# B loads ahead of C loads in SyncE's queue, and GpSimd's first softplus sum one product later

### What is the reference?

```python
# layer 0: x = x + involution(group_norm(x))
# layer 1: x = x + L1(group_norm(x)), and in L1, for each of 4 channel chunks of 64:
xz = x @ W_in.T                                  # DM=64 -> 2*DI=256
xc = silu(causal_conv(xc, W_conv) + b_conv)
x_dbl = xc @ W_xproj.T                           # RK=4, then B and C with NS=16 each
dt = softplus(x_dbl[..., :RK] @ W_dt.T + b_dt)
a = exp(dt[..., None] * A)                       # "decay"
bx = dt[..., None] * Bm[:, :, None, :] * xc[..., None]   # "drive"
def step(h, inp):
    a_t, b_t, c_t = inp
    h = a_t * h + b_t
    return (h, einsum('bdn,bn->bd', h, c_t))     # product with C, summed over NS
y = (ys + xc * D_par) * silu(z)                  # "gate"
# then W_outp, layernorm, fc1, gelu, fc2, skip, W_out, batch norm, silu
```

### What does the change do?

In SyncE's list each C load moves behind the B load of the following group of two steps; the last C load of a unit follows the first B load of the next unit, and one C load is added behind the last turn, so that the number of loads stays. The wait for B's slot and the one for C's slot keep their counts. In GpSimd's list the first of the two sums of the softplus (`relu_plus_e`, slots `F_X1` and `F_X1` + 1) stands after product 14 of a half in place of 13, and the second after 15 in place of 14. ScalarE's list keeps its order.

```diff
@@ -35,7 +35,7 @@
 DBANKS, DU_BANK, Y_BANK, W_BANK, V_BANK = 3, 3, 4, 5, 7
 
 F_Z, F_ZC, F_CONV, F_SILU, F_BC, F_BCC, F_DT, F_ABS, F_E, F_LN = 0, 1, 2, 7, 8, 9, 10, 11, 12, 14
-F_X1, F_X2, F_DTS = 13, 17, 19
+F_X1, F_X2, F_DTS = 14, 17, 19
 B_YZ, B_OUTP, B_YMC, B_YVAR, B_YRSTD, B_YN = LAG + 1, 9, 10, 11, 13, 15
 B_FC1, B_GELU, B_FC1L, B_FC2, B_XI, B_XK = 18, 20, 21, 24, 26, 29
 U_HAT, U_MEAN, U_SQ, U_VAR, U_RSTD, U_XG, U_XN, U_XN1 = 2, (3, 5), (4, 6), 7, 8, (11, 30), 13, 31
@@ -288,19 +288,25 @@
 
             sp.wait_ge(s_c, 1)
 
-            def load_bc(u, g):
+            def load_ring(u, g, w):
+                rep, loaded, used = ((brep, q_bload, q_drv), (crep, q_cload, q_prod))[w]
                 q = g * RGRP
                 j, c, n = q // NQ, q // NS % 2, q % NS
                 r = g % NGRP
-                if q % NQ == 0:
+                if q % NQ == 0 and w == 0:
                     sp.wait_ge(p_bcst, 16 * (2 * u + j + 1))
                     sp.sem_inc(q_turn, 1)
-                for rep, loaded, used, w in ((brep, q_bload, q_drv, 0), (crep, q_cload, q_prod, 1)):
-                    if not (isinstance(u, int) and u == 0 and q < RING):
-                        sp.wait_ge(used, u * (2 * NQ) + (q - RING + RGRP))
-                    sp.dma_start(rep[:, r * RGRP:(r + 1) * RGRP, :].rearrange("p r t -> p (r t)"),
-                                 bcd[j, c, w, n:n + RGRP, :].rearrange("(a r) t -> a (r t)", a=1).to_broadcast(
-                                     [P, RGRP * T])).then_inc(loaded[r], 16)
+                if not (isinstance(u, int) and u == 0 and q < RING):
+                    sp.wait_ge(used, u * (2 * NQ) + (q - RING + RGRP))
+                sp.dma_start(rep[:, r * RGRP:(r + 1) * RGRP, :].rearrange("p r t -> p (r t)"),
+                             bcd[j, c, w, n:n + RGRP, :].rearrange("(a r) t -> a (r t)", a=1).to_broadcast(
+                                 [P, RGRP * T])).then_inc(loaded[r], 16)
+
+            def load_b(u, g):
+                load_ring(u, g, 0)
+
+            def load_c(u, g):
+                load_ring(u, g, 1)
 
             def store_out(b, t, u):
                 sp.wait_ge(u_res, u * 16 + 16)
@@ -345,7 +351,12 @@
 
             def turn(b, t, v):
                 for g in range(whole):
-                    load_bc(v + 1, g)
+                    if g:
+                        load_b(v + 1, g)
+                        load_c(v + 1, g - 1)
+                    else:
+                        load_b(v + 1, 0)
+                        load_c(v, whole - 1)
                     beside(v + 1, g)
                     if g == late:
                         store_out(b, t, v)
@@ -355,7 +366,9 @@
             bc_store(0, 0)
             shift(0, 1)
             for g in range(whole):
-                load_bc(0, g)
+                load_b(0, g)
+                if g:
+                    load_c(0, g - 1)
                 beside(0, g)
             with sp.Fori(0, NB - 1) as b:
                 with sp.Fori(0, UPB) as t:
@@ -363,6 +376,7 @@
             with sp.Fori(0, UPB - 2) as t:
                 turn(NB - 1, t, sp.snap(t + (NB - 1) * UPB))
             turn(NB - 1, UPB - 2, NU - 2)
+            load_c(NU - 1, whole - 1)
             store_out(NB - 1, UPB - 1, NU - 1)
             sp.wait_ge(u_out, 16 * (NU + 1))
 
```

### What did one profiled run look like?

How to read it: one execution, slowest core, us unless ns; L and a number is a source line. 1 busy time by engine, 2 the same in 40 slices (tenths; PEclk the granted TensorE clock), 3 DMA queues, 4 the chain that set the end, 5 groups by cost and what they waited for, 6 DMA issues and landing times.

```text
span 17496.0 us, 198937 instructions
## 1 busy us (share of the span) xinstructions
PE 15152.8 (87%) x33842; PEld 5676.7 (32%) x33842; DVE 16748.0 (96%) x18597; ACT 12367.2 (71%) x16724; POOL 13684.8 (78%) x14673
## 2 busy tenths in 40 slices
PE   1776889999988989889888988899989998999888
PEld 0332333333333333333333333333333333333333
DVE  8887999999999999999999999999999999999999
ACT  0112777777777777777777777777777777777776
POOL 0001888888888888888888888888888888888887
PEclk9898888889888888998988899898898889888898
DMA  4333888888888888888888888888888888888887
GB/s 174 111 116 121 293 291 293 288 295 293 290 292 289 291 288 296 291 294 291 293 291 290 292 291 295 289 293 291 294 291 291 291 290 295 292 292 289 291 293 262
DMA packets 1353751, 4807.98 MB, mean 275 GB/s; under 512 B 157016, under 2 KB 157536, under 8 KB 1337312
## 3 DMA queue, kind: packets, MB, share of 16 engines
q1 hardware_dynamic: 1317856, 4673.21, 78.7%
q0 software_dynamic: 35840, 134.23, 3.0%
HBM read 4571.69 MB, written 167.77 MB: 271 GB/s over the span
## 4 chain that ended last, share of the span: by engine, by line
PE 26%; DVE 22%; issue 20%; POOL 16%; ACT 14%; DMA 1%; DVEq 1%; POOLq 0%; ACTq 0%; SPq 0%
POOL arena L419 13%; DVE arena L1123 12%; PE PS L877 12%; ACT arena L657 5%; DVE arena L1075 4%; PE PS L799 2%; PE PS L772 2%; PE PS L874 2%; DVE PS L1114 2%; ACT xn L559 1%; PE PS L847 1%; POOL rlu L425 1%; PE PS L854 1%; ACT vab L569 1%; PE PS L807 1%
## 5 line engine op out<-in xcount | busy, mean ns | idle before, releaser
L419 POOL TENSOR_TENSOR arena<-arena 128x512 f32<-128x512 f32 x8192 | 10550.8, 1292 | 1045.5 <-DVE arena L1123 996.6
L1123 DVE TENSOR_TENSOR_SCAN arena<-arena,init,PS 128x512 f32<-128x512 f32 x8192 | 10415.7, 1271 | 0.0
L877 PE MATMUL PS<-arena,ident 128*128 128x512 f32 x16384 | 8231.1, 639 | 3.5 <-POOL arena L419 3.2
L657 ACT ACTIVATE arena<-dt,aneg 128x512 f32<-128x512 f32 x8192 | 5457.4, 713 | 590.9 <-DVE arena L1123 568.5
L1114 DVE TENSOR_TENSOR PS<-arena,PS 128x512 f32<-128x512 f32 x8192 | 5547.0, 677 | 294.1 <-DMA arena<-bc_scratch 177.4
L877 PEld LDWEIGHTS PS<-arena,ident 128*128 128x128 f32 x16384 | 3216.7, 204 | 4877.0 <-issue 3771.0
L413 POOL TENSOR_TENSOR init<-arena,keepc 128x2 f32<-128x2 f32 x4096 | 777.8, 190 | 943.4 <-DVE arena L1123 941.9
L840 PE MATMUL PS<-yn,wfc 64*128 64x512 f32 x1536 | 759.2, 853 | 677.2 <-POOL yn L448 677.2
L393 POOL DMA_DIRECT2D x_scratch<-arena x64 | 48.4, 756 | 1587.5 <-DVEq L1079 1536.5
L753 PE MATMUL PS<-arena,dgw 128*128 128x512 f32 x2048 | 941.4, 620 | 322.4 <-DVE dgw L1061 177.7
L799 PE MATMUL PS<-xn,wconv 128*128 128x512 f32 x2048 | 990.1, 606 | 123.2 <-ACT vab L569 123.2
(11 more groups left out here) (159 smaller groups left out, 14419.4 us busy)
## 6 DMA issues: line engine op xcount, KB each, us to landing
arena<-bc_scratch SPq DMA_DIRECT2D x8192, 512.0 KB, 5.5
xn<-xn SPq DMA_DIRECT2D x512, 128.5 KB, 4.5
arena<-in_x SPq DMA_DIRECT2D x64, 1024.0 KB, 4.7
x_scratch<-arena POOLq DMA_DIRECT2D x64, 1024.0 KB, 4.6
xl<-x_scratch SPq DMA_DIRECT2D x128, 512.0 KB, 7.3
fin<-x_scratch POOLq DMA_DIRECT2D x128, 512.0 KB, 9.8
out_y<-fin SPq DMA_DIRECT2D x128, 512.0 KB, 6.1
arena<-in_x SPq DMA_DIRECT2D x48, 1152.0 KB, 5.0
```

Source lines behind the costliest of these rows:

```text
L419: pool.tensor_tensor(prod[:, r, :], hst[:, r, :], crep[:, q % RING, :], ALU.mult).then_inc(q_prod, 1)
L657: act.activation(decay[:, q % DEEP, :], dt[:, j, c * T:(c + 1) * T], ACT.Exp, scale=aneg[:, n:n + 1]).then_inc(q_exp, 1)
L877: pe.matmul(PS[:, Y_BANK, :], ident[:, :], prod[:, q % DEEP, :], start=False, stop=(n == NS - 1), skip_group_check=True).then_inc(q_sum, 1)
L1123: dve.tensor_tensor_scan(hst[:, q % DEEP, :], decay[:, q % DEEP, :], PS[:, drive_bank(q), :], init[:, q:q + 1], ALU.mult, ALU.add).then_in ...
```

### How long did it take before?

| what | value |
|---|---|
| median of 3 runs | 17482.93 us (17482.34 to 17488.95) |
| profiled execution | 17497.52 us, its span 17496.0 us |
| busy share DVE, PE, POOL, ACT | 96%, 87%, 78%, 71% |
| DMA read and written over the span | 271 GB/s |
| L1123 scan (DVE), x8192 | 10415.7 us, 1271 ns each |
| L1114 drive (DVE), x8192 | 5547.0 us, 677 ns each |
| L419 product (POOL), x8192 | 10550.8 us, 1292 ns each |
| L657 decay (ACT), x8192 | 5457.4 us, 713 ns each |

### What was predicted before the run?

The prediction took VectorE, 96% busy in the long unit loop, as setting the pace: 17483 - 177 (DRAM wait) + 30 (PE wait at the gate) = 17336, rounded up to 17340 us, range 17285 to 17430.

### Did it help?

About level: a run takes 0.16% less time than it did.

The kernel after takes 17457.78 us (median of 22 runs, 17456.47 to 17459.7) against 17483.87 us for the kernel before, timed beside it (22 runs, 17474.64 to 17510.37). The ratio is 0.9984, 95% interval 0.9978 to 0.999: faster, but by 26 us where 144 us were forecast, and above the top of the range, 17430 us. A gain of 0.16% is also the outcome "within 0.2%", to which the prediction gave a chance of 0.1.

The account below looks back on a forecast made before the run.

Parts of the forecast that it names:

- The B load goes ahead, and its wait goes: SyncE's load queue: B ahead of the preceding C load gains about 3.5 us more room; nearly all 177.4 us should go.
- What comes back: 30 us at the gate: VectorE's gate: arriving sooner, it waits longer for PE, dense with the output projection; 30 us allowed.
- GpSimd's backlog shrinks by up to 1.1 us in each unit, as a product fills its pause: GpSimd before its first softplus sum: one product fills the wait for ScalarE's exponential, so its backlog shrinks by up to 1.1 us.
- The prediction's way to a slower end: Late C delays GpSimd, whose later softplus sums hold ScalarE's logarithm: 128 us beyond the gain, about 17610 us; slower: chance 0.05.
- C is sent later and has still about 3 us: C loads, sent two steps later: 8.9 us ahead of GpSimd's product against 5.5 us to land, about 3 us left.

Follow-up runs that it names:

- the kernel with GpSimd stepping aside: Kernel after plus one wait: GpSimd does not begin product 29 of a unit before VectorE has made step 32's multiply; 17452.51 us.

### Why was the prediction wrong in size?

The prediction said: VectorE's wait for B rows from DRAM, 177.4 us, goes; 30 us come back as a longer wait for PE at the gate; 17340 us, a gain of about 144 us. Measured was 17457.78 us, a gain of 26 us. The direction was right and the size wrong: a gain of over 0.2% had a chance of 0.85, and it came to 0.16%.

- **The B load goes ahead, and its wait goes.** Right. The 177.4 us of VectorE waiting for the B and C rows are gone from the trace. The reorder of the loads without the move of the softplus sum took 17459.34 us, within 2 us of both parts together; so the reorder by itself gives the whole gain.
- **What comes back: 30 us at the gate.** This is the step that failed. About 150 of the 177 us came back, and not where it was looked for: the gate's wait fell from 122.9 to 3.1 us, while VectorE's multiply dt * xc rose from 481.5 to 767.8 us for 512 of the same operation, because at step 32 of each unit it takes 3.97 us in place of 0.67. It reads two SBUF tensors and stands until GpSimd's run of work ends. That is where the wait shows, not what sets it. With the second operand of that multiply taken from PSUM it took 0.68 us, and with GpSimd waiting for it 0.86 us; the kernel took 17450.68 and 17452.51 us, and VectorE stood 404.1 and 381.9 us for PE at the gate.
- **The main cause: a circle of waits through PE and ScalarE holds the length of a unit just below the old one, and PE's list is what holds it there.** With one matmul of PE (D * xc) left out and nothing else touched, the kernel after fell by 287 us to 17171.15 us. The same cut in the kernel before won 45 us only, 17443.47 us. So with PE's list short the change is worth 272 us and with it whole 26 us. With PE's list whole, the kernels before and after and four variants of them, 17451 to 17484 us, have quite different waits and all lose 401 to 436 us on VectorE; with the matmul out of the kernel after the loss is 126 us. The page of the profile hinted at it, from a chain with PE 26% and VectorE 22% before to PE 49% and VectorE 11% after, but only hinted: with the reorder alone the time is the same and the shares are 32% and 23%. The prediction took what VectorE waits for as what sets the time, and for PE, 87% busy, it allowed 30 us. It should have asked how far the next chain lay beneath.
- **What the prediction had no term for: the clock of PE in that circle.** While PE waits 5.96 us for ScalarE's gelu its granted clock falls from 1.00 to 0.50, and it begins its long stretch there, where two matmuls D * xc take 2.00 us in place of 0.86. The kernel after, the reorder alone, and the two kernels with the held multiply freed all take 122.88 us a unit (12287.97 to 12287.98 us for 100 units), and in all of these units of the kernel after the clock falls at the same two places. Before it was 123.18 us a unit, and with the matmul left out of the kernel after 120.60 us, and there the clock falls at changing places (for the first of its two falls 37.0 to 40.0 and 36.8 to 38.8 us behind the multiply of the middle of the unit). This is why freeing the multiply won 5 to 7 us only, as far as the traces tell; no run took the clock out of play.
- **GpSimd's backlog shrinks by up to 1.1 us in each unit, as a product fills its pause.** The backlog was read rightly: before, GpSimd works without a pause from 8008.82 to 8038.26 us. Its shrinking is wrong in effect. The wait for the exponential fell from 132.1 to 44.7 us, but GpSimd's wait for ScalarE after the logarithm rose from 2.4 to 66.9 us, and ScalarE's wait for the later sum from 102 to 385.4 us. The move alone gave 17470.66 us, ratio 0.999 (0.998 to 1.0), with the DMA wait up to 277.4 us. It freed the multiply at step 48 (1.70 to 0.68 us), and the time moved by 18 us, hardly clear of none. The prediction's way to a slower end had GpSimd's later sums hold ScalarE's logarithm, at 128 us; the hold came, 283 us more of it, and cost no time that can be seen beside the reorder.
- **C is sent later and has still about 3 us.** Borne out: no wait of GpSimd for a C load stands among its waits of after.

What stays open: the shares of PE's work, of its clock and of ScalarE in the circle were not separated, since only PE's list was shortened. That the circle passes through ScalarE, VectorE and GpSimd too is read from the chain of waits, and the part of the clock from the windows. And with the same matmul left out, the kernel with GpSimd stepping aside took 17399.97 us, 229 us more than the one without that wait; its waits (ScalarE 416.7 us for GpSimd, PE 294.3 us for ScalarE) point to GpSimd coming late, but how that chain holds PE was not tested further. So with PE's list short a kernel can still be held up by GpSimd.

### What carries over to other kernels?

Before the full length of a wait is counted as gain, look for the engine that is nearly as dense as the limiting one and ask what it would wait for if the limit went; here the next chain lay 26 us beneath and 144 us were counted on. When a wait vanishes and the time stays, compare the mean duration of every group as well as the idle times: a wait can hide in a longer instruction and then reads as busy. And removing the place where a wait shows up proves nothing of what sets the period; shorten the suspected engine's list and see whether the time follows. Last, when kernels with different waits agree to a few us, measure the period of their loop over many turns and look at the granted clock in windows: four kernels here had one period, 122.88 us.

### What did the runs show of the hardware that was not expected?

An elementwise VectorE operation with two SBUF inputs took 3.97 us in place of 0.67 us while GpSimd worked without a pause, and it was held not for the one GpSimd instruction under way but through the following ones (it began at 8140.82 us, in a run of two products from 8140.54 us and one more multiply to 8144.26 us). With one input in PSUM it took 0.68 us at the same place. The "SBUF — State Buffer" page of the Trainium skill, section "Summary: rules for kernel authors", has the second one blocked until the first finishes; here the block lasted as long as GpSimd's operations followed each other, and the measurement decides.

TensorE's granted clock fell from 1.00 to 0.50 in a wait of 5.96 us, and the loop fell in step with such changes: four kernels with different waits took 12287.97 to 12287.98 us for 100 units, with the clock falling 39.1 to 39.2 and 107.4 us behind the multiply of step 32 in each of these units of the kernel after.
